# Mask and maxima without small SBUF passes, own PSUM banks for the transposes, path chunks moved around v and the outputs, lifted rows split by two engines

**Profile.** How to read it: one execution, slowest core, us unless ns; L and a number is a source line. 1 busy time by engine, 2 the same in 40 slices (tenths; PEclk the granted TensorE clock), 3 DMA queues, 4 the chain that set the end, 5 groups by cost and what they waited for, 6 DMA issues and landing times.

```text
span 172.3 us, 3259 instructions
## 1 busy us (share of the span) xinstructions
PE 160.9 (93%) x925; PEld 116.3 (67%) x925; DVE 133.7 (78%) x329; ACT 119.3 (69%) x310; POOL 89.8 (52%) x82
## 2 busy tenths in 40 slices
PE   7999996898699999989799999999999989999993
PEld 2267762554389999856477777777777757799651
DVE  1878879765329799957999999999999967676441
ACT  2464626864698777656999999999999950177100
POOL 2594396001300399639977677777767620850010
PEclk9999999789999999999999999999999999999999
DMA  5999999970499260000000390000000000000001
GB/s 135 338 393 379 424 428 426 420 235 7 146 451 340 105 243 0 0 0 6 0 0 4 61 396 34 0 0 0 0 0 4 0 0 0 0 4 0 0 0 61
DMA packets 5162, 21.72 MB, mean 126 GB/s; under 512 B 797, under 2 KB 1565, under 8 KB 3358
## 3 DMA queue, kind: packets, MB, share of 16 engines
q1 hardware_dynamic: 5054, 21.44, 32.8%
q10 hardware_dynamic: 96, 0.12, 0.3%
HBM read 21.30 MB, written 0.26 MB: 125 GB/s over the span
## 4 chain that ended last, share of the span: by engine, by line
PE 73%; ACT 7%; POOL 7%; issue 6%; DVE 5%; ACTq 0%; DVEq 0%; POOLq 0%
PE bank L1058 9%; PE bank L1021 8%; POOL tpw L382 5%; PE bank L949 5%; PE bank L1123 4%; PE bank L909 4%; PE bank L1072 3%; PE bank L1049 3%; PE bank L1050 3%; PE bank L1008 3%; PE bank L1006 3%; PE bank L1007 3%; PE bank L1069 3%; PE bank L1060 3%; PE bank L927 3%
## 5 line engine op out<-in xcount | busy, mean ns | idle before, releaser
L388 POOL TENSOR_TENSOR ac_lo<-prod,ac_hi 128x512 fp32r<-128x512 f32 x31 | 40.0, 1290 | 14.0 <-ACT ac_hi L511 14.0
L505 ACT ACTIVATE ysel<-oh,cols 128x128 f32 (+1 forms) x96 | 31.2, 391 | 0.0
L1058 PE MATMUL bank<-ysel,prod 128*128 128x384 f32 x64 | 25.9, 486 | 0.6 <-DVE prod L790 0.6
L332 POOL TENSOR_TENSOR rstd<-ve,neghalf 128x1 f32<-128x1 f32 x5 | 3.4, 686 | 40.0 <-DVE ve L586 40.0
L420 ACT ACTIVATE tpw<-bank 128x512 f32<-128x512 f32 x31 | 16.4, 598 | 6.7 <-PE bank L909 6.5
L370 POOL TENSOR_SCALAR gsel<-src_i,iota_p 128x512 fp32r<-128x512 int32 x8 | 13.2, 1670 | 13.5 <-DMA src_i<-in_srow 13.5
L511 ACT ACTIVATE ac_hi<-prod 128x512 fp32r<-128x512 f32 x31 | 19.3, 624 | 0.9 <-DVE prod L787 0.3
L1060 PEld LDWEIGHTS bank<-oh,prod 128*128 128x128 f32 x64 | 12.1, 189 | 8.5
L787 DVE TENSOR_TENSOR prod<-bank,tpw 128x384 f32<-128x384 f32 x32 | 17.4, 544 | 0.0
L1021 PEld LDWEIGHTS bank<-hT,w 128*128 128x128 f32 x128 | 16.3, 191 | 1.5 <-issue 0.4
L790 DVE TENSOR_TENSOR prod<-tdot,tpw 128x128 f32<-128x128 f32 x32 | 16.8, 526 | 0.0
(11 more groups left out here) (178 smaller groups left out, 368.7 us busy)
## 6 DMA issues: line engine op xcount, KB each, us to landing
w<-in_w SPq DMA_DIRECT2D x8, 1024.0 KB, 20.8
l2w<-in_l2w SPq DMA_DIRECT2D x2, 2048.0 KB, 9.1
wqk<-in_wqk SPq DMA_DIRECT2D x2, 1024.0 KB, 6.9
src_i<-in_srow SPq DMA_DIRECT2D x2, 1024.0 KB, 4.9
wv<-in_wv SPq DMA_DIRECT2D x1, 1024.0 KB, 10.0
wout<-in_wout SPq DMA_DIRECT2D x1, 1024.0 KB, 14.2
brow<-in_brow SPq DMA_DIRECT2D x1, 512.0 KB, 10.8
xs<-in_x SPq DMA_DIRECT2D x1, 256.0 KB, 3.4
```

The costliest lines, as they stand in the source:

```text
L388: pool.tensor_tensor(ac_lo[b][:, :], prod[b][:, 1:5, :].rearrange("p q u -> p (q u)"), ac_hi[b][:, :], ALU.subtract).then_inc(ac_left, 1)
L505: last = act.activation(ysel[k][:, m, :], one, ACT.Copy, scale=y_of(c, m + 1))
L1058: pe.matmul(P[7][:, 0:384], p[:, 0, :], ysel[k][:, :, :].rearrange("p m n -> p (m n)"), start=first, stop=last, skip_group_check=True)
```

**Timings so far.**

- median of 3 runs: 175.14 us (174.23 to 175.29)
- profiled execution: 174.12 us, of which span 172.3 us
- PE busy: 160.9 us, 93% of the span
- DVE, ACT, POOL busy: 133.7, 119.3, 89.8 us
- MLP of layer 0: 48.5 to 74.2 us
- loop over the edges in its steady part: 86.4 to 139 us
- mean granted PE clock: 0.989 of full speed

**Task.**

```
# layer 0: masked attention, then an MLP
adj = zeros(128, 128, bool);  adj[src, dst] = True;  adj[i, i] = True
q, k, v = split(layer_norm(x) @ w_in.T + b_in)               # 8 heads of 64
scores = q @ k.T / 8 + where(adj, 0, -1e9)
x = x + softmax(scores) @ v @ w_out.T + b_out
x = x + relu(layer_norm(x) @ w1.T + b1) @ w2.T + b2          # 512 -> 2048 -> 512
# layer 1: messages over the edges (y0: 1, y1: 3 numbers of an edge)
w1, w2, w3, w4 = split(radial_mlp(edge_attr_8) @ W_mlp4)     # 512 weights an edge
s0, s1 = (x0 @ W_up0)[src], (x1 @ W_up1)[src]                # "lifted" rows, gathered
out = segment_sum(products of w1..w4, s0, s1, y0, y1, dst) @ W_out
# layer 2: GIN with an MLP 512 -> 1024 -> 512; layer 3: GCN 512 -> 64 -> 512
```

**Modification.**

- **Mask.** POOL prepares `mask` at the start of the kernel (-1e9, and 0 on the diagonal). DVE makes it final in one pass that reads the counts in PSUM: (count < 0.5) times `mask`. `adj` and `cnt_sd` are made behind the maxima, and the transposes wait for them, as they now write `P[1]`.
- **Maxima.** The reduction negates its result itself; the two small passes over `smax` are gone.
- **Banks.** The probabilities are transposed into `P[1]` and `P[2]`, their product with v goes to `P[3]`, the projection to `P[0]`. PE waits for `vn` only ahead of the product with v.
- **Path chunks.** The first four chunks stand ahead of v, two behind it; two more stand ahead of the projection than before, and two fewer behind the MLP. DVE evacuates chunks 0 and 1, behind the maxima.
- **Order on DVE.** The first `scatter_rows` moves behind `probT`, the other three stand behind `oT`.
- **POOL.** The sums `un` and `xs` wait until all probabilities are scaled. `times_y0` of chunks 0 to 5 stands ahead of `root(3)`, of 6 to 11 behind the sum that follows it, and of 22 and up (7 instead of 9) after the MLP. DVE keeps chunks 12 to 21 in the MLP.
- **Lift.** It fills two banks; ACT makes `xup_hi` and DVE `xup_lo`, half by half. The first gathers go hi, hi, lo, lo, and chunks 2 and 3 are gathered without the wait for the last evacuations.

```diff
-T_SOFT, T_ATTN, T_PROJ, T_NORM2, T_MLP, T_NORM3, T_HT = 4, 6, 8, 18, 20, 26, 28
+T_V, T_SOFT, T_ATTN, T_PROJ, T_NORM2, T_MLP, T_NORM3, T_HT = 4, 6, 8, 12, 20, 22, 26, 28
+Y0_A, Y0_B = 6, 12
...
-        by_dve = (26,)
+        by_dve = (0, 1, 26)
...
+        y0_in_mlp = range(Y0_B, T_MLP)
...
+            pool.memset(mask[:, :], NEG).then_inc(zeroed, 1)
+            pool.wait_ge(zeroed, 2)
+            pool.affine_select(out=mask[:, :], in_=mask[:, :], compare_op=ALU.not_equal, fill=0.0,
+                               base=0, pattern=[[-1, 128]], channel_multiplier=1).then_inc(consts_ready, 1)
...
+            pool.wait_ge(prob_ready, 8)
             pool.tensor_tensor(un[:, :], hn[:, :], brow[:, 0, :], ALU.add).then_inc(hb_ready, 1)
             pool.tensor_tensor(xs[:, :], xs[:, :], brow[:, 1, :], ALU.add).then_inc(hb_ready, 1)
+            for c in range(Y0_A):
+                times_y0(c)
             root(3)
...
             pool.tensor_tensor(xs[:, :], xs[:, :], xr[:, :], ALU.add).then_inc(hb_ready, 1)
+            for c in range(Y0_A, Y0_B):
+                times_y0(c)
...
-            tpw_out(range(0, 2))
+            tpw_out(range(0, T_V))
             act.wait_ge(probT_mm, 2)
-            act.activation(probT[:, 4:8, :], P[1][:, :], ACT.Copy).then_inc(probT_act, 1)
+            act.activation(probT[:, 4:8, :], P[2][:, :], ACT.Copy).then_inc(probT_act, 1)
...
-            tpw_out(range(T_PROJ, T_NORM2 - 3))
+            tpw_out(range(T_PROJ, T_NORM2 - 2))
             act.wait_ge(hT_ready, 2)
             xn_out(C_LN2W, C_LN2B)
-            tpw_out(range(T_NORM2 - 3, T_MLP))
+            tpw_out(range(T_NORM2 - 2, T_MLP))
...
-            tpw_out(range(T_NORM3 - 2, EC - 1))
+            tpw_out(range(T_NORM3, T_HT))
+            act.wait_ge(nscale_ready, 1)
+            for g in range(2):
+                act.wait_ge(lift_mm, g + 1)
+                act.activation(xup_hi[:, g * 256:g * 256 + 256], P[2 + g][:, 0:256], ACT.Copy,
+                               scale=nscale[:, :]).then_inc(lift_hi, 1)
+            tpw_out(range(T_HT, EC - 1))
...
-            link(dve.tensor_tensor(adj[:, :], P[1][:, 0:128], ident[:, :], ALU.add))
-            link(dve.tensor_scalar(mask[:, :], adj[:, :], 0.5, NEG, ALU.is_lt, ALU.mult))
+            link(dve.scalar_tensor_tensor(out=mask[:, :], in0=P[1][:, 0:128], scalar=0.5, in1=mask[:, :],
+                                          op0=ALU.is_lt, op1=ALU.mult))
...
-                link(dve.tensor_reduce(smax[:, 4 * g:4 * g + 4], prob[:, 4 * g:4 * g + 4, :], AX.X, ALU.max))
-                dve.tensor_scalar(smax[:, 4 * g:4 * g + 4], smax[:, 4 * g:4 * g + 4], -1.0, None,
-                                  ALU.mult).then_inc(max_ready, 1)
+                dve.tensor_reduce(smax[:, 4 * g:4 * g + 4], prob[:, 4 * g:4 * g + 4, :], AX.X, ALU.max,
+                                  negate=True).then_inc(max_ready, 1)
+            dve.scalar_tensor_tensor(out=cnt_sd[:, :], in0=ident[:, :], scalar=eps1[:, :], in1=P[1][:, 0:128],
+                                     op0=ALU.mult, op1=ALU.add).then_inc(counts_ready, 1)
+            dve.tensor_tensor(adj[:, :], P[1][:, 0:128], ident[:, :], ALU.add).then_inc(counts_ready, 1)
+            tpw_out(range(0, 2))
...
-            scatter_rows(0)
...
-            scatter_rows(OH_STEP)
+            scatter_rows(0)
             dve.wait_ge(o_mm, 1)
...
-            dve.tensor_tensor(xr[:, :], P[3][:, :], un[:, :], ALU.add).then_inc(xr_ready, 1)
+            dve.tensor_tensor(xr[:, :], P[0][:, :], un[:, :], ALU.add).then_inc(xr_ready, 1)
...
+            paths(range(0, T_V))
             pe.wait_ge(in_wv, 16)
...
             last.then_inc(v_mm, 1)
-            paths(range(0, T_SOFT))
-            pe.wait_ge(v_ready, 1)
-            pe.wait_ge(counts_ready, 1)
+            paths(range(T_V, T_SOFT))
+            pe.wait_ge(counts_ready, 2)
...
+            gather_hi(0, 0)
+            gather_hi(1, 1)
+            pe.wait_ge(lift_ready, 2)
+            gather_lo(0, 0)
+            gather_lo(1, 1)
+            for k in range(2, UNROLL):
+                gather_hi(k, k)
+                gather_lo(k, k)
```

More of the change, by code:

```diff
@@ L236, in gnn_stack @@
         w2_rounded, w2_split = sem("w2_rounded"), sem("w2_split")
-        lift_mm, lift_ready = sem("lift_mm"), sem("lift_ready")
+        lift_mm, lift_hi, lift_ready, nscale_ready = (
+            sem(n) for n in ("lift_mm", "lift_hi", "lift_ready", "nscale_ready"))
         gsel_ready, oh_ready, ysel_ready = sem("gsel_ready"), sem("oh_ready"), sem("ysel_ready")
@@ L719, in _ @@
             dve.wait_ge(probT_mm, 1)
-            dve.tensor_copy(probT[:, 0:4, :], P[0][:, :].rearrange("p (b n) -> p b n", b=4)).then_inc(probT_dve, 1)
-            scatter_rows(OH_STEP)
+            dve.tensor_copy(probT[:, 0:4, :], P[1][:, :].rearrange("p (b n) -> p b n", b=4)).then_inc(probT_dve, 1)
+            scatter_rows(0)
             dve.wait_ge(o_mm, 1)
-            dve.tensor_tensor(oT[:, :, :], P[2][:, :].rearrange("p (b n) -> p b n", b=4),
+            dve.tensor_tensor(oT[:, :, :], P[3][:, :].rearrange("p (b n) -> p b n", b=4),
                               cols[:, C_BV:C_BV + 4].unsqueeze(2).broadcast_to([128, 4, 128]),
                               ALU.add).then_inc(o_ready, 1)
-            scatter_rows(2 * OH_STEP)
-            scatter_rows(3 * OH_STEP)
+            for c in range(OH_STEP, EC, OH_STEP):
+                scatter_rows(c)
             def split_w2(j):
@@ L755, in _ @@
                     split_w2(j + 2)
-                for c in range(j * T_MLP // F0B, (j + 1) * T_MLP // F0B):
+                for c in y0_in_mlp[j * len(y0_in_mlp) // F0B:(j + 1) * len(y0_in_mlp) // F0B]:
                     times_y0(c)
@@ L765, in _ @@
             dve.wait_ge(rstd_ready, 4)
[L766 to L771, removed]
+            dve.tensor_scalar(nscale[:, :], rstd[:, :], MUL ** -0.5, None, ALU.mult).then_inc(nscale_ready, 1)
+            tpw_out(range(T_NORM3, T_HT))
+            dve.wait_ge(nscale_ready, 1)
+            for g in range(2):
+                half = slice(g * 256, g * 256 + 256)
+                dve.wait_ge(lift_hi, g + 1)
+                dve.scalar_tensor_tensor(out=xup_lo[:, half], in0=P[2 + g][:, 0:256], scalar=nscale[:, :],
+                                         in1=xup_hi[:, half], op0=ALU.mult, op1=ALU.subtract).then_inc(lift_ready, 1)
             def messages(c, k, first):
@@ L977, in _ @@
                     pe.wait_ge(prob_ready, 4 * g + b + 1)
-                    last = pe.transpose(P[g][:, b * 128:(b + 1) * 128], prob[:, 4 * g + b, :], ident[:, :])
+                    last = pe.transpose(P[1 + g][:, b * 128:(b + 1) * 128], prob[:, 4 * g + b, :], ident[:, :])
                 last.then_inc(probT_mm, 1)
             paths(range(T_SOFT, T_ATTN))
+            pe.wait_ge(v_ready, 1)
             pe.wait_ge(probT_dve, 1)
@@ L985, in _ @@
                     h = 2 * b + g
-                    last = pe.matmul(P[2][64 * g:64 * g + 64, b * 128:(b + 1) * 128], vn[:, h * DH:(h + 1) * DH],
+                    last = pe.matmul(P[3][64 * g:64 * g + 64, b * 128:(b + 1) * 128], vn[:, h * DH:(h + 1) * DH],
                                      probT[:, 4 * g + b, :], start=True, stop=True)
@@ L992, in _ @@
             for j in range(DB):
-                last = pe.matmul(P[3][:, :], oT[:, j, :], wout[:, j, :], start=j == 0, stop=j == DB - 1)
+                last = pe.matmul(P[0][:, :], oT[:, j, :], wout[:, j, :], start=j == 0, stop=j == DB - 1)
             last.then_inc(proj_mm, 1)
@@ L1038, in _, with gather_hi, gather_lo @@
             for j in range(4):
-                last = pe.matmul(P[2][:, j * 128:(j + 1) * 128], hT[:, j, :], wup[:, min(j, 1), :], start=True, stop=True)
-            last.then_inc(lift_mm, 1)
+                last = pe.matmul(P[2 + j // 2][:, j % 2 * 128:j % 2 * 128 + 128], hT[:, j, :], wup[:, min(j, 1), :],
+                                 start=True, stop=True)
+                if j % 2:
+                    last.then_inc(lift_mm, 1)
             paths(range(T_HT, EC))
-            pe.wait_ge(lift_ready, 1)
-            def gather(c, k, first):
-                pe.wait_ge(gsel_ready, c + 1)
-                if not first:
-                    pe.wait_ge(prod_ready, c - UNROLL + 1)
-                sel = gsel[c // (EC // 2)][:, c % (EC // 2), :]
-                pe.matmul(P[k][:, :], sel, xup_hi[:, :], start=True, stop=False)
-                pe.matmul(P[k][:, :], sel, xup_lo[:, :], start=False, stop=True).then_inc(gathered, 1)
+            def gather_hi(c, k):
+                pe.matmul(P[k][:, :], gsel[c // (EC // 2)][:, c % (EC // 2), :], xup_hi[:, :], start=True, stop=False)
+            def gather_lo(c, k):
+                pe.matmul(P[k][:, :], gsel[c // (EC // 2)][:, c % (EC // 2), :], xup_lo[:, :],
+                          start=False, stop=True).then_inc(gathered, 1)
             def scatter(c, k):
```

30 lines of the change are left out of this document (19 added, 11 removed).

**Forecast.** PE was taken to bound the MLP and loop, a DVE, ACT and PE chain the attention. 4.9 - 0.3 + 0.8 = 5.4 us off 174.12 gave 168.7, raised to 169.3 for the median; range 167.6 to 171.6.

**Outcome.** The kernel now needs 2.9% less time.

The changed kernel takes **169.75 us** (median of 4 runs, 169.61 to 170.10), the kernel before 174.97 beside it (4 runs, 174.23 to 175.29): ratio 0.971, 95% interval [0.9675, 0.9746]. The prediction was 169.3, range 167.6 to 171.6. The profiled execution took 170.10 us, its span 168.4, in place of 174.12 and 172.3.

What follows compares the result with a forecast made beforehand.

Steps and rivals of the forecast that it cites:

- Softmax: Attention, counts to scaled probabilities: second maxima at 26.15 against 28.79, probabilities at 29.9, 2.0 us earlier.
- Product with v and projection: PE behind the probabilities: product 1.15 us in place of 1.85 at full clock; projection ends at 37.7, 2.6 earlier.
- POOL and DVE to the root: Ahead of root(3): POOL and DVE passes take turns, root starts at 40.9, MLP at 43.65, 4.9 us earlier.
- the rival in which a hold lasts to the end: Ahead of root(3): each times_y0 blocks nearly to its end; root 42.2, MLP 3.6 earlier, 170.0 us; chance 0.20.
- the upper bound: Attention to MLP: DVE and POOL passes do not disturb each other; MLP 5.3 earlier, 168.3 us as rival; chance 0.17.
- The hold: POOL and DVE on SBUF: each times_y0 blocks DVE for its first 0.35 us; two-input sums block throughout.
- Inside the MLP: ACT's evacuations ahead of the first ReLU lose 0.3 us, between 0 and 0.9; DVE's ten fewer times_y0 worth nothing.
- Behind the MLP: MLP's end to loop: products and ac_hi 0.5 us earlier, first ac_lo 0.8 earlier, between 0.5 and 1.0.
- The sum: Whole kernel: 4.9 - 0.3 + 0.8 = 5.4 us off the profiled 174.12, giving 168.7.
- the 0.6 added for other executions: Whole kernel: 168.7 raised to 169.3, half-way, as the runs' median lay 1.0 above the profiled execution.

Runs made afterwards that it cites:

- e3: Changed kernel with adj first, mask from adj in SBUF, and maxima with a separate negation put back, POOL still quiet: 171.84 us, ratio 0.985.
- e6: Changed kernel with the probabilities' transposes back in the banks of v and the counts, PE waiting for vn before them: 170.12 us, ratio 0.980.
- e2: Changed kernel with DVE's four passes of oh moved from around the projection into the MLP: 171.22 us, ratio 0.982.
- e1: Changed kernel with all twelve of POOL's times_y0 behind root(3), none ahead of it: 169.31 us, ratio 0.969.
- e10: Changed kernel with no times_y0 on POOL ahead of the MLP's end, DVE doing all twenty-two inside the MLP: 168.85 us, ratio 0.967.
- e7: Changed kernel with DVE alone making xup_hi and xup_lo in passes of 512, gathers in the order of before: 170.00 us, ratio 0.977.
- e9: Changed kernel with path chunks around the projection, the MLP and behind it placed as in the kernel before: 171.09 us, ratio 0.980.
- e8: Changed kernel with POOL doing nine times_y0 behind the MLP again, chunks 28 and 29 back from DVE: 172.29 us, ratio 0.987.
- e1b: Changed kernel with all twelve times_y0 behind root(3), e1 repeated beside the unaltered changed kernel: 168.37 us, ratio 0.970.
- r_after: The changed kernel again, unaltered, as the measure for runs beside it: 170.01 us, ratio 0.978.
- e11: Kernel before with only the one-pass mask from PSUM and the self-negating maxima: 173.16 us, ratio 0.992.

**Why the prediction was right or wrong.**

Times of the run are given here less the 0.50 by which its start is later, the forecast in brackets.

- **Softmax: right.** `mask` took 0.29 (0.35), the maxima end at 26.14 (26.15) and the probabilities at 29.78 (29.9). The Trainium skill, "SBUF — State Buffer", section "Who interferes with whom", says that on trn2 a reduction never contends with GpSimd while a `tensor_scalar` can. The trace agrees: reductions took 0.69 beside `hid_lo`, the negation in e3 0.94 in place of 0.17.
- **Product with v and projection: right.** 1.09 us (1.15) at the full clock, and the projection ends at 37.58 (37.7). I credited no time to the banks themselves beyond PE's wait; e6 shows that this wait was that of ACT, late behind the maxima.
- **POOL and DVE to the root: the failed step.** "`oh` to 34.5, y0, `oh` to 35.95, y0, `oh` to 37.4, y0, `split_w2` to 38.3". As far as the second `oh` they did take turns: `un` to 31.24 (31.25), `oh` to 32.32 (32.3), `xs` to 33.46 (33.45), `oh` to 34.55 (34.5). From there they did not. The waiting `times_y0` did not come between two passes that DVE issued back to back, so the first two took 2.95 and 1.95 where I had 0.91 and a turn. The six ended at 41.93 (40.87), the root started at 41.90 (40.9), 2.45 after its operand in place of 0.8, and the MLP started 3.87 earlier against the first pass, not 4.9. DVE lost less than I took: `xr` starts at 37.62 (38.2), as soon as the projection is over. So the 3.87 lies near the 3.6, and the root near the 42.2, of the rival in which a hold lasts to the end, but its mechanism is not what happened, as in it the further waits come on both sides. e2, with the same queue and no `oh` beside it, gained 5.34; e1 and e10, with the queue out of the way, 5.36, the upper bound (5.3).
- **The hold: a different size on either side.** Of the Trainium skill's rule that the holder keeps the shared pair for the whole instruction ("SBUF — State Buffer", section "Who interferes with whom"), DVE's half agrees: POOL stood still to the end of each pass. POOL's half doesn't, for this form: the fourth pass of `oh`, issued at 36.11 in the trace, lost 0.20 (1.41 for 1.21), while the multiplication went on to 36.89. I had taken 0.35.
- **Inside the MLP: too careful.** The start of the MLP's last matmul lies 25.37 behind its first, before 25.26: 0.1 lost where I took 0.3. That the multiplications are worth nothing on either engine, e10 confirms.
- **Behind the MLP: right.** Against the start of the MLP's last matmul `ac_hi` is ready 0.48 earlier (0.5) and the first `ac_lo` starts 0.69 earlier (0.8); PE's first matmul with it comes 11.98 behind in place of 12.67. The split of the lift is worth nothing (e7), as PE's chunks alone set the gathers. It takes both fewer chunks, without which `ac_hi` itself is 0.63 later (e9), and fewer multiplications, without which POOL's lateness spreads (e8).
- **The sum.** 4.9 - 0.3 + 0.8 became 3.87 - 0.11 + 0.69; A and B together lost 4.40, forecast 5.4. The profiled execution's later start took back 0.5, so 170.1 against the 168.7 of the sum. That the predicted 169.3 lies near the median is luck in part: the 0.6 added for other executions covered part of the missing 1.0, and the other executions of the changed kernel did not lie above the profiled one.

Not tried: the first four chunks ahead of v by themselves, and a gap between DVE's passes in which POOL could start. What decides whether a waiting instruction comes between two of the other engine stays open: `oh` came between `un` and `xs`, also issued back to back, `times_y0` and e8's product did not.

**What to carry to other kernels.**

Work handed to an engine that also owns a small step of the chain is best put behind that step, however idle the engine looks: six multiplications ahead of the root cost 1.5 us, and twelve behind it nothing. Where VectorE and GpSimd both read SBUF, don't count on their taking turns: here a waiting instruction sometimes came between two that the other engine issued back to back and sometimes did not, so put the whole run into the range, and not one pass of it. An edit of a contended stretch can be worth little until the other work has left it (the probabilities came 0.6 us earlier by it alone, 1.45 in the final order).

**What was not expected of the hardware.**

- Shutting out runs both ways and across instructions: a multiplication of POOL through the rest of one pass of DVE and the whole of the next (2.95 us for 0.92), a product of DVE through two of POOL's (2.57 for 0.28). It is no rule: DVE's first `oh` came between POOL's `un` and `xs`, and `xs` took 2.28 for 1.28.
- The start of the kernel is not fixed. The first matmul on the features lies at 6.48 us in e1 and at 5.43 in the same kernel as e1b, and the span follows (167.6 and 166.3):

```profile
6.48 0.94 PE L905 MATMUL bank<-feat_wm 16*128 16x512 f32 x4
```

```profile
5.43 1.14 PE L905 MATMUL bank<-feat_wm 16*128 16x512 f32 x8
```

- PE's clock fell behind a wait of 1.50 us in e3 and held behind 1.43 at the same place in r_after. The length of the wait alone does not decide it: behind 1.37 in e11, at another place, it fell too. Nor does the kernel alone: of 26 executions of the kernel before in the later comparisons, 11 ran at a mean clock of 0.996 or 0.997 and took 173.43 to 173.79, 15 at 0.98 to 0.99 and took 173.73 to 175.25. No run here tells what decides, and no trace of the kernel before at the higher mean clock was kept.
